# Linear attention: who takes a chunk's four score banks out of PSUM

## The chip, the cores and the metric

The kernel runs on one core of a Trainium2 chip. The core has five engines that run their own instruction streams and meet at semaphores: TensorE (PE in the rows; its weight loads are PEld), VectorE (DVE), ScalarE (ACT), GpSimd (POOL) and SyncE (SP, which issues DMAs). In this kernel TensorE writes its results to eight PSUM banks; VectorE and ScalarE take them out, and GpSimd works on SBUF. The metric is the device time of one execution in microseconds, median of the timed runs.

## The reference

The program has two attention layers with an MoE layer behind each. The change is in the first one, a linear attention over x of shape (4, 512, 256), 16 heads of 16, chunks of positions with a running state:

```python
q = (q @ fq1_w.T + fq1_b) * (q @ fq2_w.T + fq2_b)
k = (k @ fk1_w.T + fk1_b) * (k @ fk2_w.T + fk2_b)
kv = cumulative sum over chunks of k.T @ v, shifted by one chunk
inter = q @ kv                                  # what came before the chunk
s = where(tril(ones), q @ k.T, 0)               # scores inside the chunk
intra = s @ v
o = inter + intra
o = o * rsqrt(mean(o * o) + EPS) * norm_w
return o @ wo.T
```

The result does not depend on the chunk length; the kernel uses chunks of 128 positions.

## The kernel before

The kernel is written instruction by instruction: each engine has its program, and the order on an engine is the order in the code. The first layer's loop runs over four batches (0 to 3), and in each over four chunks (0 to 3) of 128 positions. For one batch, `attention_a(b)` projects q, k and v, and then comes the chunk part, from about 30 to 49 us of the trace in batch 0 (88 to 112 in batch 1, 151 to 170 in batch 2, 210 to 229 in batch 3).

What a chunk c consists of:

- `scores(c)` on TensorE (L1643): 24 matmuls fill four PSUM banks (r = 0 to 3), each with 128 keys x 4 heads x 128 queries. Which banks these are, `SCORE_BANKS` says; from chunk 2 on they are banks of earlier chunks, so `scores(c)` waits until those are read.
- The banks go out to SBUF with the pairs that the mask excludes set to zero. VectorE multiplies banks 0 and 1 by a mask as it reads them (L1266, `s_st` counts them). ScalarE copies banks 2 and 3 as they are (L858, `s_ac`), and GpSimd then masks each in place (L671, an affine select, `s_am`).
- `state(n)` (L1656) adds k.T @ v into bank 5, and VectorE writes the masked state `kvm` (L1273, `state_out`). All three states of a batch are there before `state_products(1)`.
- `state_products(c)` (L1667) multiplies the state with q, and `products(c)` (L1677, 32 matmuls, `s_pv`) adds scores @ v to the same bank. `products(c)` waits for all four banks to be out and masked.
- VectorE copies the raw output (L1242, `outputs_raw`, `s_oc`). ScalarE squares it (L850), TensorE sums the squares (L1688), VectorE takes the reciprocal (L1281, L1284), ScalarE the square root (L815, `widen`), TensorE transposes the scales (L1696, `scales_turned`, `s_bc`), VectorE multiplies (L1249, `scaled`, `s_on`).
- When chunk 3 is through, the output projection starts (the L1596 matmuls on `w_o`).

The order on TensorE is `scores(2)`, `products(1)`, `scales_turned(0)`, `state_products(2)`, `squares_summed(1)`, `scores(3)`, `products(2)`, `scales_turned(1)`, `state_products(3)`, and so on. `state_products(c)` waits for `scaled(c-2)`, since the two use the same bank. Banks 2 and 3 of a chunk go to the same SBUF tiles in every chunk, so their copies wait until `products(c-1)` has read the tiles; banks 0 and 1 alternate between two pairs of tiles and need only `products(c-2)`. Between these, ScalarE and VectorE split weights for later stages into high and low parts (L793, L1073), ScalarE first. In batch 1 a tile that takes scores of an odd chunk is also the source of a long DMA fill, whose end (`l_fill`) VectorE awaits before chunk 1, and GpSimd issues scatter DMAs (L662) between its masks.

Of the kernel before, what the change touches and what calls it, by code (L numbers as in the profile page):

```python
# [7 lines left out]
ALU = mybir.AluOpType  # L8
# [8 lines left out]
P = 128  # L17
# [115 lines left out]
def build(nc, x_in, wqk, wv_t, wo_t, fmap, vecs, qkv_t, out_t, rows_b, gu_t, down_t, consts, sel_in, out):  # L133
    ctx = ExitStack()
    with ctx:
# [277 lines left out]
        s_st = sem("s_st")  # L413
        s_ac = sem("s_ac")
# [229 lines left out]
        def _(pool):  # L644
# [20 lines left out]
            def attention_a(b):  # L665
                def masks(c):

                    for r in (2, 3):
                        pool.wait_ge(s_ac, 8 * b + 2 * c + r - 1)
                        part = scores_at(b, c, r).rearrange("p (h c) -> p h c", h=4)  # L670
                        nc.gpsimd.affine_select(part, part, [[0, 4], [1, P]], ALU.is_ge, 0.0, 0, -1).then_inc(s_am, 1)  # L671

                if b > 1:
                    rows_out(b - 1)
                for c in range(T):
                    masks(c)
                    if b == 1:
                        if c == 0:
                            pool.wait_ge(l_fill, 48)
                        rows_out(0, (2 * c, 2 * c + 2))  # L680
# [101 lines left out]
        def _(act):  # L782
# [14 lines left out]
            def attention_a(b):  # L797
                def split_qk_hi(n, half, is_q):

                    act.wait_ge(s_qk, 4 * b + n)  # L800
                    if not is_q:
                        nc.scalar.copy(ks[:, 0, half, :], qk[:, half, :]).then_inc(s_sph, 1)
                    else:
                        for odd in range(2):
                            nc.scalar.activation(qs[:, 0, half, odd, :], qk[:, 2 + half, :], ACT.Copy,
                                                 scale=cst[:, C_EVEN + odd:C_EVEN + odd + 1]).then_inc(s_sph, 1)

                def widen(c):

                    act.wait_ge(s_im, 4 * b + c + 1)  # L810
                    if c == 0:
                        act.wait_ge(s_spl, 6 * b + 6)
                    if c >= 2:
                        act.wait_ge(s_bc, 4 * b + c - 1)
                    nc.scalar.activation(wide_at(c).rearrange("p (h d) -> p h d", d=DK),  # L815
                                         inv_ms[:, c % 2, :, None].broadcast_to([P, H, DK]), ACT.Sqrt).then_inc(s_wd, 1)

                def high_out(c):

                    act.wait_ge(s_on, 4 * b + c + 1)  # L820
                    cols = slice(c * P, (c + 1) * P)
                    nc.scalar.copy(xt[:, 0, :, cols], on[:, :, cols]).then_inc(s_onh, 1)

                for j in range(4):
                    act.wait_ge(s_pj, 4 * b + j + 1)
                    if j >= 2:
                        act.wait_ge(s_qk, 4 * b + j - 1)
                    nc.scalar.activation(work[:, j % 2, :], bank[:, (2 * j + 2) % 8, :], ACT.Identity,
                                         bias=vec[:, (V_Q1, V_Q1, V_K1, V_K1)[j]:(V_Q1, V_Q1, V_K1, V_K1)[j] + 1]
                                         ).then_inc(s_tmp, 1)  # L830
                    if j >= 1:
                        split_qk_hi(j, (j - 1) % 2, j - 1 < 2)
                    for i in BESIDE[b, j]:
                        high_part(i)
                split_qk_hi(4, 1, False)
                for t in range(T):
                    act.wait_ge(s_vp, 2 * b + t // 2 + 1)
                    nc.scalar.copy(v_at(t, 0, H), bank[:, 2 + t // 2, (t % 2) * D:(t % 2 + 1) * D].rearrange(
                        "p (n a e) -> p n a e", a=2, e=DK)).then_inc(s_vs, 1)
                for i in range(2):  # L840
                    act.wait_ge(s_kt, 2 * b + i + 1)
                    nc.scalar.copy(ktok[:, :, i * P:(i + 1) * P], bank[:, 4 + i, :].rearrange("p (t n) -> p t n", t=T)
                                   ).then_inc(s_ktok, 1)
                nc.scalar.activation(spare[:, :], cst[:, C_ONE:C_ONE + 1], ACT.Sqrt)
                def squares(c):

                    act.wait_ge(s_oc, 4 * b + c + 1)
                    if c:
                        act.wait_ge(s_qm, T * b + c)
                    nc.scalar.activation(sq.rearrange("p (k l) -> p k l", k=KD), on[:, :, c * P:(c + 1) * P], ACT.Square  # L850
                                         ).then_inc(s_sq, 1)

                def scores_out(c, r):

                    act.wait_ge(s_sc, 4 * b + c + 1)
                    if c:
                        act.wait_ge(s_pv, 4 * b + c)
                    nc.scalar.copy(scores_at(b, c, r), bank[:, SCORE_BANKS[c][r], :]).then_inc(s_ac, 1)  # L858

                scores_out(0, 2)  # L860
                scores_out(0, 3)
                for i in BESIDE[b, 4]:
                    high_part(i)
                scores_out(1, 2)
                squares(0)
                scores_out(1, 3)
                widen(0)
                scores_out(2, 2)
                squares(1)
                scores_out(2, 3)  # L870
                high_out(0)
                widen(1)
                scores_out(3, 2)
                squares(2)
                scores_out(3, 3)
                high_out(1)
                widen(2)
                squares(3)
                high_out(2)
                widen(3)  # L880
                high_out(3)
# [159 lines left out]
        def _(dve):  # L1041
# [183 lines left out]
            def attention_a(b):  # L1225
# [34 lines left out]
                def scores_out(c):  # L1260

                    dve.wait_ge(s_sc, 4 * b + c + 1)
                    if c >= 2:
                        dve.wait_ge(s_pv, 4 * b + c - 1)
                    for r in range(2):
                        nc.vector.tensor_tensor(scores_at(b, c, r).rearrange("p (h c) -> p h c", h=4),  # L1266
                                                bank[:, SCORE_BANKS[c][r], :].rearrange("p (h c) -> p h c", h=4),
                                                tri[:, None, :].broadcast_to([P, 4, P]), ALU.mult).then_inc(s_st, 1)
# [302 lines left out]
        def _(pe):  # L1571
# [55 lines left out]
            def attention_a(b):  # L1627
                def scores(c):

                    if c == 0:  # L1630
                        pe.wait_ge(s_spl, 6 * b + 6)
                        pe.wait_ge(s_vs, T * b + T)
                    if c == 1:
                        pe.wait_ge(s_st, 8 * b + 2)
                    if c >= 2:
                        pe.wait_ge(s_ac, 8 * b + 2 * (c - 1))
                        pe.wait_ge(s_st, 8 * b + 2 * c)
                    cols = slice(c * P, (c + 1) * P)
                    for half in range(KD):
                        for n, (a, q) in enumerate(PASSES):  # L1640
                            for r in range(4):
                                part = slice(32 * r, 32 * r + 32)
                                ins = nc.tensor.matmul(bank[:, SCORE_BANKS[c][r], half * 2 * P:(half + 1) * 2 * P],  # L1643
                                                       ks[part, a, half, cols], qs[part, q, half, :, cols],
                                                       start=(n == 0), stop=(n == 2))
                    ins.then_inc(s_sc, 1)
# [22 lines left out]

                def products(c):  # L1670

                    pe.wait_ge(s_st, 8 * b + 2 * (c + 1))
                    pe.wait_ge(s_am, 8 * b + 2 * (c + 1))
                    for hp in range(4):
                        half, odd = hp // 2, hp % 2
                        for r in range(4):
                            ins = nc.tensor.matmul(bank[32 * r:32 * r + 32, 4 + c % 2, half * P:(half + 1) * P],  # L1677
                                                   vp[:, c, half * 4 + r, 2 * odd:2 * odd + 2, :],
                                                   scores_at(b, c, r)[:, hp * P:(hp + 1) * P],
                                                   start=(c == 0 and odd == 0), stop=(odd == 1), skip_group_check=True,  # L1680
                                                   tile_position=(0, 32 * r))
                    ins.then_inc(s_pv, 1)
# [498 lines left out]
```

## Time and profile before

| | |
|---|---|
| Median of 3 runs | 873.96 us (872.28 to 881.14) |
| The profiled execution's own time | 878.27 us, its span 876.5 us |
| PE busy | 765.7 us (87%) |
| DVE busy | 568.5 us (65%) |
| ACT busy | 405.2 us (46%) |
| POOL busy | 282.4 us (32%) |
| Granted TensorE clock, mean | 0.957 |

Busy shares are averages over stages that are bound by different things. In the chunk parts the engines hand small pieces to each other, and what counts there is which wait ends last. "PEclk" and the clock column of a stretch give the granted clock as a share of full speed, 1.00 for 2.4 GHz and 0.50 for 1.2 GHz.

### The profile page before, as it was taken

Reading aid. Unit: us, or ns where it says so; the run is one execution under the profiler, and the core shown is the slowest. Engines: PE = TensorE matmul, PEld = TensorE weight load, DVE = VectorE, ACT = ScalarE, POOL = GpSimd, SP = SyncE. Lnnn points to the kernel's source line nnn. Section 1 sums busy time; section 2 is a strip of 40 time slices with the busy share of each in tenths; the row PEclk is TensorE's granted clock in tenths of the full one; section 3 lists DMA queues with packets and bytes.
Section 4 is the critical chain, followed back from the end, with each engine's and each line's share of the span. In section 5 each row is a group of like instructions: output and inputs, shape, how many; then the busy total and the mean of one; then the engine's idle time right before and its main releaser. Section 6 shows DMA issues by size and latency. Waiting matters only on the chain.

```text
span 876.5 us, 16827 instructions
## 1 busy us (share of the span) xinstructions
PE 765.7 (87%) x5616; PEld 565.0 (64%) x5616; DVE 568.5 (65%) x1722; ACT 405.2 (46%) x908; POOL 282.4 (32%) x389
## 2 busy tenths in 40 slices
PE   6889899899889999888899898988898988899970
PEld 5768668677667888654457444844475445799860
DVE  5677577676665666468657872877487736555535
ACT  3655446447424555226634552537354532255531
POOL 2110513214242444214513442345225312334432
PEclk9999799999989999989999998999999999899995
DMA  9999303004013333325004510272015201434328
GB/s 274 284 284 291 118 14 98 2 4 143 13 62 91 110 111 110 115 64 178 25 1 127 181 30 1 62 225 53 1 40 139 64 2 35 129 110 122 111 68 286
DMA packets 61451, 91.58 MB, mean 104 GB/s; under 512 B 8120, under 2 KB 46008, under 8 KB 61368
## 3 DMA queue, kind: packets, MB, share of 16 engines
q1 hardware_dynamic: 54168, 71.23, 28.2%
q0 software_dynamic: 6816, 18.75, 6.6%
q8 instruction: 48, 0.79, 0.4%
q10 hardware_dynamic: 384, 0.52, 0.3%
q14 instruction: 35, 0.29, 0.1%
HBM read 36.60 MB, written 41.29 MB: 89 GB/s over the span
## 4 chain that ended last, share of the span: by engine, by line
PE 51%; DVE 11%; ACT 4%; DMA 3%; issue 3%; POOL 0%; SPq 0%; DVEq 0%; ACTq 0%
PE bank L1829 9%; PE bank L1849 7%; PE bank L1590 7%; PE bank L2012 5%; PE bank L1610 4%; PE bank L1937 3%; PE bank L1780 3%; PE bank L1992 2%; PE bank L1839 2%; PE bank L1897 2%; PE bank L1819 2%; DMA yg<-ytd 1%; DMA big<-ks 1%; DVE mx L1450 1%; PE bank L1970 1%
## 5 line engine op out<-in xcount | busy, mean ns | idle before, releaser
L696 POOL DMA_INDIRECT ytd<-ys,ydest x78 | 75.1, 962 | 132.9 <-ACT ys L928 129.8
L1829 PE MATMUL bank<-w_ex,xT 128*128 x468 | 94.7, 337 | 3.6 <-DVE xT L1385 2.0
L662 POOL DMA_INDIRECT xsd<-xf,sidx x64 | 63.6, 994 | 91.0 <-DVE sidx L1164 72.2
L1829 PEld LDWEIGHTS bank<-w_ex,xT 128*128 128x128 f32 x468 | 73.2, 188 | 9.6 <-issue 8.6
L1610 PE MATMUL bank<-ident 128*128 128x512 bf16 x318 | 79.0, 387 | 0.0
L1590 PE MATMUL bank<-xt,w_sg 128*128 128x512 f32 x288 | 74.1, 407 | 4.6 <-ACT xt L787 4.6
L1849 PE MATMUL bank<-w_ex,hT 88*128 x468 | 75.8, 298 | 2.7 <-ACT hT L921 2.2
L1849 PEld LDWEIGHTS bank<-w_ex,hT 88*128 88x128 f32 x468 | 60.4, 189 | 11.5 <-issue 9.9
L1590 PEld LDWEIGHTS bank<-xt,w_sg 128*128 128x128 f32 x288 | 53.1, 192 | 20.3 <-ACT xt L787 5.6
L650 POOL TENSOR_TENSOR rstd<-vl,cst 128x2 f32<-128x2 f32 x32 | 24.3, 759 | 126.7 <-DVE vl L1050 126.7
L1390 DVE TENSOR_TENSOR hT<-bank,hT 88x256 fp32r<-88x256 f32 x78 | 32.8, 421 | 44.7 <-ACT hT L921 44.7
L971 ACT ACTIVATE work<-bank 128x512 f32<-128x512 f32 (+1 forms) x96 | 45.2, 526 | 25.4 <-PE bank L1992 25.4
L1780 PE MATMUL bank<-w_sd,big 128*128 128x256 f32 x288 | 44.0, 310 | 8.0 <-DVE big L1347 8.0
L671 POOL TENSOR_SCALAR_AFFINE_SELECT work<-work 128x512 f32<-128x512 f32 x32 | 20.2, 638 | 93.3 <-ACT work L858 93.3
L1992 PE MATMUL bank<-big 64*128 64x512 f32 (+3 forms) x256 | 42.3, 367 | 8.7 <-ACT qk L971 5.5
L787 ACT CAST xt<-bank 128x512 fp32r<-128x512 f32 x32 | 17.2, 590 | 69.8 <-PE bank L1578 69.2
L936 ACT ACTIVATE work<-bank 128x176 f32<-128x176 f32 x78 | 24.8, 318 | 51.7 <-PE bank L1829 51.5
L1610 PEld LDWEIGHTS bank<-ident 128*128 128x128 bf16 x318 | 28.5, 99 | 31.0 <-issue 3.0
L1411 DVE TENSOR_TENSOR work<-bank,work 128x176 f32<-128x176 f32 x78 | 26.6, 341 | 32.9 <-ACT work L936 32.9
L928 ACT COPY ys<-bank 128x256 f32<-128x256 f32 x78 | 29.1, 373 | 39.7 <-PE bank L1849 39.7
L1897 PE MATMUL bank<-ident,neg 128*128 128x128 bf16 (+1 forms) x192 | 35.6, 243 | 12.5 <-DVE mx L1451 4.5
L1780 PEld LDWEIGHTS bank<-w_sd,big 128*128 128x128 f32 x288 | 40.7, 213 | 9.0 <-DVE big L1347 8.4
(234 smaller groups left out, 1847.2 us busy)
## 6 DMA issues: line engine op xcount, KB each, us to landing
xsd<-rowb SPq DMA_DIRECT2D x3, 5590.0 KB, 46.6
xg<-xsd SPq DMA_DIRECT2D x78, 130.0 KB, 2.2
yg<-ytd SPq DMA_DIRECT2D x5, 1024.0 KB, 6.9
big<-edge SPq DMA_DIRECT2D x32, 128.0 KB, 3.0
big<-xt SPq DMA_DIRECT2D x64, 64.0 KB, 2.1
big<-ks SPq DMA_DIRECT2D x56, 64.0 KB, 2.1
xd<-xb SPq DMA_DIRECT2D x6, 512.0 KB, 3.2
ex_raw<-in_gu_t SPq DMA_DIRECT2D x16, 176.0 KB
```

The costliest lines, as they stand in the source:

```text
L662: pool.indirect_dma_start(xsd, bass.IndirectOffsetOnAxis(sidx[:, n % 2, j, t:t + 1], 0), xf[:, t, :], None).then_inc(l_sc, 16)
L696: pool.indirect_dma_start(ytd, bass.IndirectOffsetOnAxis(ydest[:, j:j + 1], 0), ys[:, j % NYS, :], None).then_inc(l_ys[j % NYS], 16)
L971: nc.scalar.activation(probs_at(tau, a)[:, c:c + n], bank[:, NQB + (tau * NJ + y) % NKB, 0:n], ACT.Exp, scale=DK ** -0.5).then_inc(s_e, 1)
L1390: nc.vector.tensor_tensor(hT[0:IH, j % 2, 1], bank[0:IH, 4 + j % 2, 0:2 * P].rearrange("p (i n) -> p i n", i=2), hT[0:IH, j % 2, 0].bitcas ...
L1590: ins = nc.tensor.matmul(dst, weight(a, k), xt[:, c, k, :], start=(n == 0), stop=(n == 3 * KD - 1))
L1610: nc.tensor.matmul(bank[:, o, :], ident16[:, :], ident16[:, None, :].broadcast_to([P, 4, P]), start=True, stop=True, skip_group_check=True)
L1780: ins = nc.tensor.matmul(bank[:, t // 2, (t % 2) * D:(t % 2 + 1) * D], hs[:, 2 * i + a, t * P:(t + 1) * P], w_sd[:, c, i, :], start=(i == ...
L1829: ins = nc.tensor.matmul(bank[:, 2 + j % 2, 0:2 * I], xT[:, j % 2, a, k, :], w_ex[:, bass.ds(w + (c * KD + k) * 2 * I, 2 * I)], start=(n = ...
L1849: ins = nc.tensor.matmul(bank[:, 6 + j % 2, 0:D], hT[0:IH, j % 2, a, i, :], w_ex[0:IH, bass.ds(w + GU_W + (c * 2 + i) * D, D)], start=(n = ...
L1897: nc.tensor.matmul(bank[:, o, c:c + n * P].rearrange("p (n c) -> p n c", n=n), neg16[:, :], ident16[:, None, :].broadcast_to([P, n, P]), s ...
L1992: ins = nc.tensor.matmul(bank[:, o[a], c:c + L - kb * P], stack[part, tau % NSL, 0, kb * P:(kb + 1) * P], stack[part, tau % NSL, 1, kb * P ...
L2012: ins = nc.tensor.matmul(bank[row:row + 32, 7, kb * P:L], vp[:, kb, 2 * u + odd, 2 * a:2 * a + 2, :], probs_at(odd, place)[:, c0 + c:c0 + ...
```

## The change

VectorE now takes banks 0, 1 and 2 of each chunk, masking as it reads; ScalarE copies bank 3 alone, and GpSimd masks that one. VectorE waits for `products(c-1)` before bank 2, as ScalarE had done. The counts that TensorE waits for are adapted; its own order is unchanged.

```diff
             def attention_a(b):
                 def masks(c):
 
-                    for r in (2, 3):
-                        pool.wait_ge(s_ac, 8 * b + 2 * c + r - 1)
-                        part = scores_at(b, c, r).rearrange("p (h c) -> p h c", h=4)
-                        nc.gpsimd.affine_select(part, part, [[0, 4], [1, P]], ALU.is_ge, 0.0, 0, -1).then_inc(s_am, 1)
+                    pool.wait_ge(s_ac, 4 * b + c + 1)
+                    part = scores_at(b, c, 3).rearrange("p (h c) -> p h c", h=4)
+                    nc.gpsimd.affine_select(part, part, [[0, 4], [1, P]], ALU.is_ge, 0.0, 0, -1).then_inc(s_am, 1)
...
-                scores_out(0, 2)
                 scores_out(0, 3)
                 for i in BESIDE[b, 4]:
                     high_part(i)
-                scores_out(1, 2)
                 squares(0)
                 scores_out(1, 3)
                 widen(0)
-                scores_out(2, 2)
                 squares(1)
                 scores_out(2, 3)
                 high_out(0)
                 widen(1)
-                scores_out(3, 2)
                 squares(2)
                 scores_out(3, 3)
...
                     if c >= 2:
                         dve.wait_ge(s_pv, 4 * b + c - 1)
-                    for r in range(2):
+                    for r in range(3):
+                        if c and r == 2:
+                            dve.wait_ge(s_pv, 4 * b + c)
...
                     if c == 1:
-                        pe.wait_ge(s_st, 8 * b + 2)
+                        pe.wait_ge(s_st, 12 * b + 2)
                     if c >= 2:
-                        pe.wait_ge(s_ac, 8 * b + 2 * (c - 1))
-                        pe.wait_ge(s_st, 8 * b + 2 * c)
+                        pe.wait_ge(s_ac, 4 * b + c - 1)
+                        pe.wait_ge(s_st, 12 * b + 3 * (c - 1) + 2)
...
                 def products(c):
 
-                    pe.wait_ge(s_st, 8 * b + 2 * (c + 1))
-                    pe.wait_ge(s_am, 8 * b + 2 * (c + 1))
+                    pe.wait_ge(s_st, 12 * b + 3 * (c + 1))
+                    pe.wait_ge(s_am, 4 * b + c + 1)
```

On VectorE, from chunk 1 of batch 0 to the scaling in chunk 2, the order before is this (`qk` and `xf` are the SBUF tiles of banks 0 and 1 in an odd chunk, `work` those of the other banks, `kvm` the state, `xn` the raw output):

```order
L1266 TENSOR_TENSOR qk<-bank,cst 128x512 [waits s_sc]
L1266 TENSOR_TENSOR xf<-bank,cst 128x512
L1273 TENSOR_TENSOR kvm<-bank,cst 128x256 [waits s_kv]
L1242 COPY xn<-bank 128x2x128 [waits s_pv]
L1281 TENSOR_SCALAR ms<-bank 128x16 [waits s_qm]
L1284 RECIPROCAL inv_ms<-ms 128x16 [waits s_me]
L1266 TENSOR_TENSOR work<-bank,cst 128x512 [waits s_pv,s_sc]
L1266 TENSOR_TENSOR work<-bank,cst 128x512
L1242 COPY xn<-bank 128x2x128 [waits s_pv]
L1249 TENSOR_TENSOR xn<-xn,bank 128x2x128 [waits s_oc,s_bc]
```

and with the change:

```order
L1263 TENSOR_TENSOR qk<-bank,cst 128x512 [waits s_sc]
L1263 TENSOR_TENSOR xf<-bank,cst 128x512
L1263 TENSOR_TENSOR work<-bank,cst 128x512 [waits s_pv]
L1270 TENSOR_TENSOR kvm<-bank,cst 128x256 [waits s_kv]
L1237 COPY xn<-bank 128x2x128 [waits s_pv]
L1278 TENSOR_SCALAR ms<-bank 128x16 [waits s_qm]
L1281 RECIPROCAL inv_ms<-ms 128x16 [waits s_me]
L1263 TENSOR_TENSOR work<-bank,cst 128x512 [waits s_pv,s_sc]
L1263 TENSOR_TENSOR work<-bank,cst 128x512
L1263 TENSOR_TENSOR work<-bank,cst 128x512 [waits s_pv]
L1237 COPY xn<-bank 128x2x128 [waits s_pv]
L1244 TENSOR_TENSOR xn<-xn,bank 128x2x128 [waits s_oc,s_bc]
```

A third L1263 (the new number of L1266) that waits for `s_pv` now stands ahead of the state write in chunk 1, and ahead of the raw output and the scaling in chunk 2. In chunk 0 a third one stands ahead of the first state write in the same way.

On ScalarE, from the weight split of batch 0 to the end of chunk 2, before (L858 a bank copy, L850 squares, L815 square root):

```order
L793 CAST w_sd<-sd_raw 128x768 [waits l_pc6]
L858 COPY work<-bank 128x512 [waits s_pv,s_sc]
L850 ACTIVATE work<-xn 128x256 [waits s_oc]
L858 COPY work<-bank 128x512 [waits s_pv,s_sc]
L815 ACTIVATE qk<-inv_ms 128x256 [waits s_spl,s_im]
L858 COPY work<-bank 128x512 [waits s_pv,s_sc]
L850 ACTIVATE work<-xn 128x256 [waits s_qm,s_oc]
L858 COPY work<-bank 128x512 [waits s_pv,s_sc]
```

and with the change (L857, L849, L814):

```order
L792 CAST w_sd<-sd_raw 128x768 [waits l_pc6]
L849 ACTIVATE work<-xn 128x256 [waits s_oc]
L857 COPY work<-bank 128x512 [waits s_pv,s_sc]
L814 ACTIVATE qk<-inv_ms 128x256 [waits s_spl,s_im]
L849 ACTIVATE work<-xn 128x256 [waits s_qm,s_oc]
L857 COPY work<-bank 128x512 [waits s_pv,s_sc]
```

The copy ahead of the squares is gone; the one left stands behind the squares, which wait for `s_oc`, the raw output that VectorE writes.

## Rows read from the trace of the kernel before

**Rows 1.** The page: busy time by engine, granted clock in 40 slices

```profile
PE 765.7 (87%) x5616; PEld 565.0 (64%) x5616; DVE 568.5 (65%) x1722; ACT 405.2 (46%) x908; POOL 282.4 (32%) x389
...
PEclk9999799999989999989999998999999999899995
```

**Rows 2.** Waits of PE, 28 to 232 us: for whom, total, times, longest

```profile
PE bank L1667 <- DVE xn L1249: 5.8, 8, 0.8
PE bank L1667 <- DVE kvm L1273: 3.4, 4, 1.1
...
PE bank L1677 <- POOL work L671: 1.5, 6, 0.3
```

**Rows 3.** Line L1266: count, ns min/median/max, starts, shape

```profile
L1266 DVE TENSOR_TENSOR work<-bank,cst x16: 680/686/692, 30.9 to 219.6; 128x512 f32<-128x512 f32 x16
```

**Rows 4.** Timeline, batch 0, chunk 2: start, length, engine, line [idle before]

```profile
39.12 1.29 DVE L1266 TENSOR_TENSOR work<-bank,cst 128x512 f32<-128x512 f32 x2 [0.46 <-PE bank L1643]
...
40.21 0.59 ACT L858 COPY work<-bank 128x512 f32<-128x512 f32 x1 [1.09 <-PE bank L1677]
40.33 0.41 DVE L1242 COPY xn<-bank 128x256 f32<-128x256 f32 x1
40.66 0.41 DVE L1249 TENSOR_TENSOR xn<-xn,bank 128x256 f32<-128x256 f32 x1
40.78 0.42 ACT L850 ACTIVATE work<-xn 128x256 f32<-128x256 f32 x1
...
41.10 0.57 ACT L858 COPY work<-bank 128x512 f32<-128x512 f32 x1
...
41.22 0.68 PE L1667 MATMUL bank<-qk,kvm 128*128 128x128 f32 x4 [0.76 <-DVE xn L1249]
...
41.73 0.64 POOL L671 TENSOR_SCALAR_AFFINE_SELECT work<-work 128x512 f32<-128x512 f32 x1 [0.23 <-ACT work L858]
```

**Rows 5.** Timeline, batch 0, chunks 0 and 1

```profile
32.08 1.06 ACT L858 COPY work<-bank 128x512 f32<-128x512 f32 x2
...
33.02 0.84 ACT L793 CAST w_sd<-sd_raw 128x768 fp32r<-128x768 f32 x1
...
33.90 0.96 DVE L1073 TENSOR_TENSOR w_sd<-sd_raw,w_sd 128x768 fp32r<-128x768 f32 x1 [1.36 <-ACT w_sd L793]
...
34.10 1.08 PE L1677 MATMUL bank<-work,vp 128*32 128x128 f32 x32 [0.21 <-POOL work L671]
...
35.10 0.68 DVE L1266 TENSOR_TENSOR qk<-bank,cst 128x512 f32<-128x512 f32 x1
...
36.77 0.71 PE L1667 MATMUL bank<-qk,kvm 128*128 128x128 f32 x4 [0.81 <-DVE kvm L1273]
```

**Rows 6.** Timeline, batch 3, chunks 0 and 1

```profile
213.61 0.71 PE L1656 MATMUL bank<-vp,xn 128*128 128x128 f32 x4
...
214.68 0.41 DVE L1273 TENSOR_TENSOR kvm<-bank,cst 128x256 f32<-128x256 f32 x1
```

**Rows 7.** Timeline, batch 1, chunks 1 and 2

```profile
93.69 0.69 DVE L1266 TENSOR_TENSOR qk<-bank,cst 128x512 f32<-128x512 f32 x1 [0.23 <-DMA xsd<-rowb]
...
95.36 0.71 PE L1667 MATMUL bank<-qk,kvm 128*128 128x128 f32 x4 [1.14 <-DVE kvm L1273]
...
99.79 0.42 DVE L1242 COPY xn<-bank 128x256 f32<-128x256 f32 x1 [0.79 <-PE bank L1677]
...
100.39 0.42 DVE L1249 TENSOR_TENSOR xn<-xn,bank 128x256 f32<-128x256 f32 x1 [0.17 <-PE bank L1696]
```

**Rows 8.** Stretches: length, busy PE, PEld, DVE, ACT, POOL, clock, DMA

```profile
39.01:47.81 8.80, 7.11 (x147) 5.85 (x143) 5.51 (x14) 4.47 (x11) 2.55 (x4) 1.00 1.06 292
97.80:111.35 13.55, 12.34 (x143) 9.99 (x143) 5.74 (x14) 4.20 (x10) 8.36 (x10) 0.50 0.21 73
218.90:227.72 8.82, 7.01 (x147) 5.78 (x143) 5.52 (x14) 4.49 (x11) 2.55 (x4) 1.00 0.01 2
92.97:97.80 4.83, 2.95 (x38) 2.38 (x37) 2.95 (x9) 1.89 (x4) 3.37 (x4) 0.98 0.42 118
```

## The prediction

> **What bounds the kernel now.** I read the page first, then the waits of TensorE, then the timeline of the stage that is changed. TensorE is busy 87% of the span, VectorE 65%, and the granted clock is near full except in short dips [rows 1]. So the program as a whole is TensorE's, and an edit of the other engines counts only where TensorE waits for them. Between 28 and 232 us, which holds all four chunk parts, TensorE waited 5.8 us for the scaled output (8 waits, the first matmuls of `state_products(2)` and `(3)` in each batch) and 3.4 us for the state write (4 waits, `state_products(1)`), both written by VectorE; for GpSimd's masks it waited 1.5 us in all [rows 2]. The path through a chunk is therefore VectorE's line, not the copy and mask of banks 2 and 3.
>
> The timeline of chunk 2 shows why [rows 4]. VectorE's two bank reads start at 39.12 and 39.73, and the raw output starts at 40.33, at once behind them; the scaling follows at 40.66 and `state_products(2)` at 41.22, after 0.76 us of waiting. At 40.21, meanwhile, ScalarE starts its copy of bank 2, which no one on this path needs. The mask of bank 3 starts at 41.73 while TensorE still has squares and scores ahead of the products.
>
> **The change, part by part.** One VectorE bank read costs (40.33 - 39.12) / 2 = 0.61 us of its line [rows 4]; its own duration is 0.69 us [rows 3], the upper bound. The lower bound is 0, if VectorE had idle time there.
>
> *Chunks 2 and 3, at full clock.* The new read needs the same `s_pv` as the raw output. The raw output starts at once behind the second read [rows 4], so there is no idle time between them to put the third in: it starts at 40.33, and the raw output, the scaling and `state_products` all come 0.61 us later. ScalarE's squares start at 40.78, behind its copy of bank 2 and the raw output alike; with the copy gone they wait for the raw output only, which is 0.61 us later. So the copy of bank 3 and its mask move back by 0.61 us as well, and freeing ScalarE gives nothing. Nor does one mask of 0.64 us less on GpSimd, or batch 1's scatter issues coming that much earlier, beyond the 1.5 us that masks cost TensorE. Per batch 2 x 0.61 = +1.22 us, in batches 0, 2 and 3.
>
> *Chunk 1.* Here the third read stands ahead of the last state write, which `state_products(1)` waits for (36.77, after 0.81 us) [rows 5]: +0.61 us. The added wait for `s_pv` costs nothing in it: `products(0)` is through at 34.10 + 1.08 = 35.18, before the second read ends; behind it on VectorE stand that state write and the raw output.
>
> *Chunk 0, the gain.* ScalarE's two copies and the weight split behind them start at 32.08 and 33.02, so a copy takes (33.02 - 32.08) / 2 = 0.47 us. VectorE's low part starts at 33.90 after 1.36 us of waiting for that split, and the reads of chunk 1 follow it [rows 5]: all of it comes 0.47 us earlier. The third read of chunk 0 lies in those 1.36 us, and so do the 0.61 us by which it pushes the first state write; I price that at 0 (if this cover were too short, up to 0.61). `products(0)`, which waits 0.21 us for the mask, starts that much earlier. In batch 3 the low part is shorter: the next state write (214.68) cannot come before `state(1)` ends at 213.61 + 0.71 = 214.32, so the gain is about 0.28 us [rows 6].
>
> *Batch 1.* VectorE waits there for the DMA fill until 93.69, and had been idle for 0.23 us [rows 7]. That end is not moved. Of what batch 0 hands over, 0.23 + 0.47 (batch 1's own gain) = 0.70 us are absorbed. Chunk 1 then costs 0.61. Chunks 2 and 3 run at half clock [rows 8]: the raw output starts at 99.79 and the scaling only at 100.39, since it waits for the transposed scales. With the third read at 99.79 the raw output starts at 100.40 and the scaling 0.33 us behind it (40.33 to 40.66 in rows 4, so [rows 4, 7]), at 100.73: +0.34 us each.
>
> Sum: batch 0 -0.47 + 0.61 + 1.22 = 1.36; batch 1 -0.70 + 0.61 + 0.68 = 0.59; batch 2 like batch 0, 1.36; batch 3 -0.28 + 0.61 + 1.22 = 1.55. Together **+4.9 us**. Behind each chunk part TensorE goes straight on, so nothing takes this back.
>
> *The clock.* From the start of `products(1)` to the output projection batches 0 and 3 need 8.80 and 8.82 us at clock 1.00; the same work takes 13.55 us in batch 1 at 0.50, 4.75 us more [rows 8]. Ahead of this fall TensorE was busy 2.95 of 4.83 us, and it had waited 1.14 us in one piece [rows 7, 8]. With the change the waits of 0.76 us become 1.37. The 0.81 us of chunk 1 becomes 0.81 + 0.14 (its net delay, 0.61 - 0.47) + 0.21 (`products(0)` and what follows it end earlier) = 1.16 us [rows 4, 5]. None is shorter than the one ahead of that fall. Batches 0, 2 and 3 have three such waits each. The price is unknown: 0 if the clock holds, 3 x 4.75 = 14.2 us if it falls in all of them ahead of chunk 1's products. I take one fall half way through, 4.75 / 2 = 2.4 us, because the work between the waits is the same dense work that kept the clock up so far, and three falls would need three coincidences.
>
> The Trainium skill, "TensorE: Matmul & The Clock Gate", in "A second HAM failure mode: psum-queue depth-cycling", says that frequent short idles between groups of matmuls make the clock swing between its levels; this speaks against the change, and batch 1's fall agrees. By it the sum would lie toward the upper end.
>
> The forecast is 4.9 + 2.4 = **+7.3 us**. The sum is made in an execution of 878.27 us; I carry it to the median of the runs, 873.96, which gives **881.3 us**.
>
> **Rivals.**
>
> *A, the clock holds in batches 0, 2 and 3.* For it: nine waits of up to 0.81 us there left it up [rows 2, 4, 5]. Against it: the waits get longer than the one of batch 1. Result 873.96 + 4.9 = 878.9 us. The same page, in "Why this matters for your kernels", asks only that long idle gaps between bursts be avoided; by that rule it would be this case. Batch 1's fall behind a wait of 1.14 us speaks against that reading.
>
> *B, it falls in two or all three.* 4.9 + 9.5 to 14.2: 888 to 893 us. For it: the three batches look alike. Against it: the time of the fall against the chunks differs from batch to batch.
>
> *C, the third read is hidden.* It would have to be that the raw output is not what starts the chain; the gain of chunk 0 and the three reads then nearly cancel: 873 to 875 us. Against it the rows of chunk 2, gapless on VectorE.
>
> *D, faster.* Place: the products, waiting for banks 2 and 3 to go through ScalarE and GpSimd. If that were the path, one copy and one mask less would give back at most the 1.5 us of waits for masks [rows 2]; TensorE would be denser, and batch 1's clock might hold, another 4.75 us: 873.96 - 6.3 = 867.7 us. It decides if the new read costs VectorE's line less than about 0.05 us a chunk. Against it: only 1.5 of the 10.7 us of these waits go to masks.
>
> **How the numbers follow.** Forecast (one fall in part) 0.42, A 0.28, B 0.17, C 0.08, D 0.05. The range runs from 876.5 (A with the reads at two thirds of their price) to 891 (into B); C, D and the top of B are left out, less than 0.2. A measurement of this kernel can tell about 1%, 8.7 us, from no change. Slower by over 1% means above 882.7: B, and somewhat over half of the forecast's case (its fall lying early), 0.40. Faster by over 1% is below 865.2, the end of D: 0.03. Within 1%: 0.57.
>
> **What would show it.** In the changed kernel's timeline of batch 0: three VectorE reads back to back in chunk 2 and the raw output 1.8 us behind the first, not 1.21. TensorE's waits for L1249's successor near 1.37 us each, their sum near 5.8 + 8 x 0.61 less what the slow clock hides, and its waits for masks still small. The first low part behind chunk 0 0.47 us earlier. From `products(1)` to the output projection 10.0 us where the clock is 1.00, more where it falls. The forecast is wrong if those stretches stay at 8.8 us, or if the clock is low in all four.

## The result and the profile after

The changed kernel takes 890.67 us in the median of 4 runs (885.59 to 892.08), the kernel before 877.43 us in the same comparison (4 runs, 872.28 to 881.14): a ratio of 1.0143, with a 95% interval of 1.0087 to 1.0198. It is slower, by 13.2 us between the medians and as much between the spans of the two profiled executions (889.7 and 876.5). The ratios here and below leave out runs that lie over 1.5% above the fastest of their kernel; the medians beside them are of all runs.

The page of the changed kernel, busy time by engine and granted clock in 40 slices, answers to [rows 1]:

```profile
PE 777.2 (87%) x5616; PEld 572.4 (64%) x5616; DVE 576.8 (65%) x1738; ACT 396.5 (45%) x892; POOL 271.7 (31%) x373
...
PEclk9999889799999999989989998999899999899995
```

VectorE gained 16 instructions and 8.3 us, ScalarE and GpSimd lost 16 each and 8.7 and 10.7 us. TensorE executes the same instructions and is busy 11.5 us longer: its clock was lower, 0.942 against 0.957 in the mean.

Waits of TensorE in the chunk parts (who for whom, us in total, times, longest), against [rows 2]:

```profile
PE bank L1664 <- DVE xn L1244: 9.1, 8, 1.4
PE bank L1664 <- DVE kvm L1270: 5.0, 4, 1.4
```

5.8 us have become 9.1 and 3.4 have become 5.0, 4.9 us more together. Waits for masks have gone from 1.5 us to 0.3. The timeline of chunk 3 of batch 0, where the clock was full, answers to [rows 4] (start, length, engine, line, operation, idle time before):

```profile
44.51 0.69 DVE L1263 TENSOR_TENSOR qk<-bank,cst 128x512 f32<-128x512 f32 x1 [0.47 <-PE bank L1640]
45.12 0.68 DVE L1263 TENSOR_TENSOR xf<-bank,cst 128x512 f32<-128x512 f32 x1
...
45.71 0.68 DVE L1263 TENSOR_TENSOR work<-bank,cst 128x512 f32<-128x512 f32 x1
46.31 0.42 DVE L1237 COPY xn<-bank 128x256 f32<-128x256 f32 x1
46.64 0.41 DVE L1244 TENSOR_TENSOR xn<-xn,bank 128x256 f32<-128x256 f32 x1
46.76 0.42 ACT L849 ACTIVATE work<-xn 128x256 f32<-128x256 f32 x1 [2.27 <-DVE xn L1237]
...
47.20 0.81 PE L1664 MATMUL bank<-qk,kvm 128*128 128x128 f32 x4 [1.36 <-DVE xn L1244]
```

VectorE makes three reads back to back, and the raw output (L1237) 1.80 us behind the first read instead of 1.21. The state products wait 1.36 us instead of 0.76. ScalarE had been idle for 2.27 us when the squares could start, so its freed time went nowhere. In chunks 0 and 1 of batch 0:

```profile
33.06 0.96 DVE L1068 TENSOR_TENSOR w_sd<-sd_raw,w_sd 128x768 fp32r<-128x768 f32 x1 [0.27 <-ACT w_sd L792]
...
36.53 0.71 PE L1664 MATMUL bank<-qk,kvm 128*128 128x128 f32 x4 [1.33 <-DVE kvm L1270]
```

The low part waits 0.27 us for ScalarE instead of 1.36 [rows 5].

The stretches from `products(1)` to the output projection, batches 0 to 3 (length, busy time of PE, PEld, DVE, ACT, POOL, granted clock, DMA), answer to [rows 8]:

```profile
39.01:50.62 11.61, 9.15 (x146) 7.24 (x143) 6.60 (x16) 3.22 (x8) 1.27 (x2) 0.79 1.07 268
101.47:114.43 12.96, 10.81 (x147) 8.53 (x143) 6.68 (x16) 3.22 (x8) 6.24 (x8) 0.63 0.15 52
164.58:178.65 14.07, 12.21 (x146) 9.89 (x143) 6.51 (x16) 3.34 (x9) 1.27 (x2) 0.51 0.01 3
227.43:238.35 10.92, 7.92 (x146) 6.51 (x143) 6.51 (x16) 3.33 (x9) 1.27 (x2) 0.91 0.01 3
```

None is at full clock. Before, three of four were, at 8.80 to 8.82 us. The fall in batch 1, which the kernel before had too, came later here: 12.96 us against 13.55. So there are two losses, the waits and the clock, and what is to be settled is whether the clock fell because of the waits.

### The profile page after: what moved, and what is told of

Same layout as the page of the kernel before. It is cut to its first block, busy times and chain, and to the rows that moved or that the text cites. A ratio compares the mean times of both kernels' runs of the same rounds, so it can differ in the third digit from the quotient of the medians.

```text
span 889.7 us, 16799 instructions
## 1 busy us (share of the span) xinstructions
PE 777.2 (87%) x5616; PEld 572.4 (64%) x5616; DVE 576.8 (65%) x1738; ACT 396.5 (45%) x892; POOL 271.7 (31%) x373
## 4 chain that ended last, share of the span: by engine, by line
PE 50%; DVE 11%; ACT 4%; DMA 3%; issue 3%; POOL 0%; SPq 0%; DVEq 0%; ACTq 0%
PE bank L1826 9%; PE bank L1846 7%; PE bank L1587 7%; PE bank L2009 5%; PE bank L1607 4%; PE bank L1934 3%; PE bank L1777 2%; PE bank L1989 2%; PE bank L1836 2%; PE bank L1894 2%; PE bank L1816 2%; DMA yg<-ytd 1%; DVE mx L1447 1%; DMA big<-ks 1%; PE bank L1967 1%
## 5 line engine op out<-in xcount | busy, mean ns | idle before, releaser
L2009 PE MATMUL bank<-work,vp 128*32 128x512 f32 (+3 forms) x256 | 47.0, 483 | 0.0
L1445 DVE TENSOR_REDUCE mx<-bank 128x1 f32<-128x512 f32 x64 | 41.1, 684 | 7.4 <-PE bank L1934 5.7
```

What stands on the lines that cost most here:

```text
L1445: nc.vector.tensor_reduce(mx[:, n, 3:4], src, AX_X, ALU.max).then_inc(s_xf, 1)
L2009: ins = nc.tensor.matmul(bank[row:row + 32, 7, kb * P:L], vp[:, kb, 2 * u + odd, 2 * a:2 * a + 2, :], probs_at(odd, place)[:, c0 + c:c0 + ...
```

## The experiments

**Theory.** VectorE's line through a chunk is one bank read longer; TensorE waits for it; and those longer waits make the clock fall. **Rival 1:** the clock's falls are chance and have nothing to do with the waits. **Rival 2:** the path is bank 3's, over ScalarE and GpSimd, pushed back behind the raw output. **Rival 3:** VectorE has too much to do, wherever the third read stands.

The clock differs from one execution to the next. To compare it I use low-clock time, 2 x (1 - mean granted clock) x span of a run, which is the time spent at 1.2 GHz if there are two levels. In 29 runs of the kernel before on one chip a line through span against low-clock time rises by 0.38 us per us (correlation 0.96): most of the spread of a kernel's runs is this. Two kernels are compared "at equal low-clock time" by fitting such a line to all their runs of one group of timings, with one slope and an offset between them; the offset is given with its 95% interval.

### The waits filled, the line left long

```diff
                 state(2)
+                unread(2, 4)
                 state_products(1)
...
                 scales_turned(0)
+                unread(0, 5)
                 state_products(2)
...
                 scales_turned(1)
+                unread(6, 5)
                 state_products(3)
```

> The changed kernel, with 4, 5 and 5 idle-filling matmuls (128x512 bf16, result not read, into a bank that is free then) ahead of state_products(1), (2) and (3). They take about 0.21 us each at full clock, so 0.85 and 1.07 us, less than the waits of 1.33 and 1.36 us of the changed kernel. Theory (VectorE's line is 0.61 us longer a chunk, and the longer waits let the clock fall): VectorE's line is as long as in the changed kernel, the clock stays at 1.00 in batches 0, 2 and 3, products(1) to output projection takes 10.0 us there instead of 11.6, 14.1 and 10.9; the whole lands near the kernel before + 1 to + 6 us, 5 to 10 us under the changed kernel. Rival 1 (the clock's falls have nothing to do with these waits): low stretches as many as in the changed kernel and the time the same or later by the filling. Rival 2 (path through ScalarE and GpSimd): same as rival 1.

`unread(o, n)` issues n matmuls into bank o whose result nobody reads.

Measured: 879.71 us (12 runs) beside 873.48 for the kernel before (29 runs), ratio 1.0075 (1.0040 to 1.0110). Two of the four stretches from `products(1)` to the output projection, and TensorE's waits:

```profile
98.85:108.86 10.01, 9.16 (x157) 6.69 (x153) 6.35 (x16) 3.33 (x9) 5.97 (x7) 1.00 0.16 55
157.88:167.88 10.00, 9.16 (x157) 6.69 (x153) 6.35 (x16) 3.33 (x9) 1.27 (x2) 1.00 0.00 0
```

```profile
PE bank L1664 <- DVE xn L1244: 2.3, 8, 0.3
PE bank L1664 <- DVE kvm L1270: 1.4, 3, 0.6
```

All four take 10.00 or 10.01 us at clock 1.00, against a forecast of 10.0. VectorE's line is as long as in the changed kernel, only TensorE no longer stands still, and the median low-clock time is 62 us, against 66 in the kernel before and, with the long line and no filling, 97 (the version with bank 3 ahead of the squares, below) and 97 to 100 (the changed kernel, in its two comparisons). The profiles put the difference in the changed stage: from `scores(0)` to the output projection, over four batches, low-clock time is 32 us in the changed kernel's first profile and 0 here, and in the rest of the span 71 and 63 us. Rival 1 falls: with the waits filled the falls in the chunk parts are gone, and nothing else was changed. The time is at the upper end of what I had expected, 6.2 us over the kernel before; the next experiment shows of what it is made up.

### The kernel before, with filling

Its edit is the same with 3 matmuls at each of the three places.

> The kernel before, with 3 such matmuls (0.64 us) ahead of state_products(1), (2), (3), inside its waits of 0.76 to 1.14 us. Theory: batches 0, 2, 3 stay at 8.8 us from products(1) to the output projection, batch 1 may stay at full clock and then gives back up to 4.75 us: 0 to 5 us under the kernel before. Against the changed kernel with filling it shows the cost of VectorE's line alone, 4.9 us (up to 5.4 if batch 1 is at full clock in both). Rival 1: batch 1 at half clock as before, no gain.

Measured: 875.84 us (12 runs), ratio 1.0015 (0.9985 to 1.0045). The gain of up to 5 us did not come, though batch 1 is at full clock in its profile:

```profile
98.46:107.27 8.81, 8.30 (x152) 6.30 (x149) 5.51 (x14) 4.48 (x11) 7.22 (x9) 1.00 0.18 63
```

The median low-clock time is 65 us, against 66 without filling. If the fall in batch 1 that [rows 8] shows came in most executions of the kernel before, filling should have lowered this; so it seems not to be typical, though only one execution without filling was profiled. Between the two filled kernels, all at full clock, lies the price of VectorE's line: 10.01 - 8.81 = 1.20 us for chunks 2 and 3 of a batch, as forecast (1.22). In time the two are 3.9 us apart in the median and 5.1 (+- 0.9) at equal low-clock time, against a forecast of 4.9 to 5.4: this is what the longer line costs when the clock plays no part. Filling has a price of its own: at equal low-clock time the kernel before is 1.9 us (+- 0.7) slower with it. Line and filling together are the 7.0 us (+- 0.6) by which the first filled kernel lies above the kernel before at equal low-clock time. In batch 0 the profile shows something else, a stop in the middle of `products(2)` for which no engine is named:

```profile
45.02 0.38 PE L1677 MATMUL bank<-work,vp 128*32 128x128 f32 x2 [1.38 <-issue]
```

The first filled kernel and the kernels without filling have no such stop of over 0.2 us; it came again in two filled versions below (0.4 and 1.2 us, batch 0). What it is, no run here tells. It may be part of why filling gave nothing.

### The third read moved behind the raw output

```diff
-                    for r in range(3):
-                        if c and r == 2:
-                            dve.wait_ge(s_pv, 4 * b + c)
+                    for r in range(2):
+                        score_out(c, r)
...
                 outputs_raw(0)
+                score_out(1, 2)
                 mean_squares(0)
...
                 scaled(0)
+                score_out(2, 2)
                 mean_squares(1)
...
                 scaled(1)
+                score_out(3, 2)
                 low_out(0)
```

(`score_out(c, 2)` is the read with its wait for `s_pv`; in chunk 0 it stands behind the first state write.)

> The changed kernel, with VectorE's third bank read moved behind the raw output and the scaling (chunk 0: behind the first state write; chunk 1: behind the last state write and the raw output). No filling. Theory: the waits ahead of state_products are back at 0.76 us in chunks 2 and 3, products(1) to output projection is back at 8.8 us, the clock falls as rarely as before: within 3 us of the kernel before, chunk 0's gain of 0.47 us a batch kept. Rival 2 (the mask path decides, freed ScalarE gives gain): products come earlier than in the kernel before, so under 8.8 us. Rival 3 (VectorE's total work decides, not the place): as slow as the changed kernel.

Measured: 870.79 us (10 runs), ratio 0.9966 (0.9937 to 0.9994) to the kernel before. Chunk 3 of batch 0:

```profile
43.79 0.41 DVE L1237 COPY xn<-bank 128x256 f32<-128x256 f32 x1
44.12 0.41 DVE L1244 TENSOR_TENSOR xn<-xn,bank 128x256 f32<-128x256 f32 x1
...
44.45 0.68 DVE L1259 TENSOR_TENSOR work<-bank,cst 128x512 f32<-128x512 f32 x1
44.56 0.57 ACT L857 COPY work<-bank 128x512 f32<-128x512 f32 x1
44.68 0.68 PE L1672 MATMUL bank<-qk,kvm 128*128 128x128 f32 x4 [0.76 <-DVE xn L1244]
...
45.20 0.77 POOL L670 TENSOR_SCALAR_AFFINE_SELECT work<-work 128x512 f32<-128x512 f32 x1 [3.45 <-ACT work L857]
...
46.11 0.27 PE L1682 MATMUL bank<-qk,vp 128*32 128x128 f32 x1 [0.40 <-POOL work L670]
```

The same instructions on the same engines, in another place: the state products wait 0.76 us again, the third read (44.45) runs beside TensorE. The whole loss of the changed kernel is gone, and its gain stays: from `scores(0)` to `products(1)` batches 0 to 3 take 8.70, 9.16, 8.57 and 8.40 us, against 9.18, 10.18, 9.05 and 8.58 before. (In batch 1 the filled kernel before took 9.64 us, so some 0.5 of the 1.02 us there are this gain; the profile of [rows 7] has a wait for the DMA fill that these two lack.) Rival 3 falls. The median low-clock time is 61 us with no matmul added, so what brought it down in the first experiment was the end of the long waits, not something else that filling does. At equal low-clock time this version is 0.9 us (+- 0.6) faster than the kernel before. From `products(1)` on each batch takes 8.93 us at full clock, 0.12 more than before:

```profile
153.61:162.54 8.93, 7.01 (x147) 5.78 (x143) 6.36 (x16) 3.33 (x9) 1.40 (x2) 1.00 0.02 4
```

The last row of the timeline shows why: the mask of bank 3 now ends last.

### Bank 3's copy ahead of the squares, the third read as in the changed kernel

```diff
-                squares(1)
                 scores_out(2, 3)
+                squares(1)
```

(the same in chunks 1 and 3)

> The changed kernel, with ScalarE's copy of bank 3 ahead of the squares in chunks 1 to 3, so that it no longer waits for VectorE's raw output behind the third read. Theory: nothing comes back, since state_products waits for VectorE's scaling: 10.0 us from products(1) to output projection at full clock, time within 3 us of the changed kernel, apart from where the clock falls. Rival 2 (what costs is bank 3's copy and mask, pushed back behind the raw output): most of the loss comes back, waits ahead of the products vanish, time within 3 us of the kernel before.

Measured: 888.67 us (4 runs), ratio 1.0162 (1.0104 to 1.0220); nothing came back. Chunk 2 of batch 0:

```profile
40.12 0.59 ACT L857 COPY work<-bank 128x512 f32<-128x512 f32 x1 [1.10 <-PE bank L1674]
40.77 0.64 POOL L670 TENSOR_SCALAR_AFFINE_SELECT work<-work 128x512 f32<-128x512 f32 x1 [4.65 <-ACT work L857]
40.84 0.41 DVE L1237 COPY xn<-bank 128x256 f32<-128x256 f32 x1
...
41.73 0.68 PE L1664 MATMUL bank<-qk,kvm 128*128 128x128 f32 x4 [1.36 <-DVE xn L1244]
```

Bank 3 is copied before the raw output is even read, and TensorE still waits 1.36 us, for VectorE. Rival 2 falls. This kernel was timed in one group with 29 runs of the kernel before and has the changed kernel's waits, so it splits the loss: the span is 886.9 against 871.7 us in the median, 15.2 more; low-clock time is 96.7 against 66.2, 30.5 more, which at 0.38 is 11.6 us. About 3.6 are left for the longer line (3.5 +- 1.5 at equal low-clock time). That is less than the 4.9 us by which the waits grew and the 5.1 between the filled kernels; a wait partly covered by a slow clock would explain it, but the interval is wide.

### The changed kernel again

> The changed kernel again, timed beside the others of this group. Theory: its low-clock time is about 30 us longer than that of the kernel before and this makes two thirds of the loss; 885 to 892 us. Rival 1 (its many low stretches were chance): the low-clock time comes down to that of the kernel before and the time to about +5 us.

Measured, in a second group of timings: 892.27 us (6 runs) beside 881.49 (29 runs), ratio 1.0116 (1.0064 to 1.0168); low-clock time 100 against 79 us. Its profile, from `products(1)` on, batches 0 to 3:

```profile
40.02:51.02 11.00, 8.09 (x146) 6.66 (x143) 6.49 (x16) 3.33 (x9) 1.27 (x2) 0.89 1.07 258
102.57:113.74 11.17, 8.52 (x146) 6.83 (x143) 6.44 (x16) 3.33 (x9) 5.94 (x7) 0.85 0.14 49
162.74:173.74 11.00, 8.01 (x146) 6.59 (x143) 6.49 (x16) 3.33 (x9) 1.27 (x2) 0.90 0.01 4
223.35:235.03 11.68, 9.11 (x146) 7.26 (x143) 6.59 (x16) 3.22 (x8) 1.27 (x2) 0.79 0.01 3
```

Batch 3 ahead of that, from `scores(0)` on, and its first wait for the state write:

```profile
214.17:223.35 9.18, 7.37 (x125) 5.96 (x125) 6.12 (x13) 4.37 (x9) 1.27 (x2) 0.96 0.09 29
...
220.82 0.71 PE L1664 MATMUL bank<-qk,kvm 128*128 128x128 f32 x4 [0.99 <-DVE kvm L1270]
```

Again no stretch at full clock, but other places and lengths than in its first profile (0.79, 0.63, 0.51, 0.91). In the three profiles with the long waits unfilled (the changed kernel twice, and the version above) all twelve of these stretches are below full clock. In the five profiles of kernels whose state products wait as in the kernel before (that kernel, the late read, and three below) 17 of 20 are at 1.00; the other three are all in batch 1, where TensorE had waited 1.1, 6.1 and 6.4 us for the state write. That it falls is a property of the kernel; when, of the execution. The chunk parts hold 14 us of low-clock time in this profile, against 32 in the first. In batch 3 the clock had already fallen when `products(1)` began, behind a wait of 0.99 us, so the 1.14 us of [rows 7] are no border.

The kernel before is 8 us slower in this group than in the first. Part of that may be the DMA fill of batch 1, which ends late in the other three profiles of this group (next experiment) and in none of the first; this profile has no such wait.

### VectorE takes three banks in chunk 0 only

```diff
-                    for r in (2, 3):
+                    for r in (2, 3) if c else (3,):
...
-                scores_out(0, 2)
                 scores_out(0, 3)
...
-                    for r in range(2):
+                    for r in range(2 if c else 3):
```

(edits to the kernel before; the semaphore counts follow)

> VectorE takes three banks out only in chunk 0; chunks 1 to 3 as in the kernel before. Theory: scores(0) to products(1) is 0.47 us shorter in batches 0 and 2, 0.28 in batch 3, products(1) to output projection stays 8.8 us at full clock: 1 to 3 us under the kernel before. Rival 3 (more work on VectorE costs wherever it stands): at or above the kernel before.

Measured: 880.50 us (12 runs) beside 881.49, ratio 0.9966 (0.9930 to 1.0001), at the edge of what these runs tell. By rows the gain is there; batch 2, from `scores(0)` to `products(1)` and from there on:

```profile
152.62:161.19 8.57, 7.08 (x125) 5.75 (x125) 5.73 (x12) 5.25 (x10) 1.91 (x3) 1.00 0.01 3
161.19:169.98 8.79, 7.00 (x147) 5.78 (x143) 5.52 (x14) 4.46 (x11) 2.54 (x4) 1.00 0.01 4
```

8.57 against 9.05 us, 0.48 less (forecast 0.47), in batch 3 8.41 against 8.58, 0.17 less (forecast 0.28). In batch 1 the fill ends late in this execution and hides everything ahead of it:

```profile
98.33 0.69 DVE L1265 TENSOR_TENSOR qk<-bank,cst 128x512 f32<-128x512 f32 x1 [5.18 <-DMA xsd<-rowb]
```

5.18 us of waiting, against 0.23 in [rows 7].

### Half a bank more on VectorE, waits filled

```diff
                         if c and r == 2:
                             dve.wait_ge(s_pv, 4 * b + c)
+                            nc.vector.tensor_tensor(work[:, 4, D:2 * D]..., bank[:, SCORE_BANKS[c][r], 0:D]...,
+                                                    tri[:, None, :].broadcast_to([P, 2, P]), ALU.mult)
```

> The changed kernel with filling (5, 6 and 6 matmuls), and in chunks 1 to 3 one more VectorE read, of half a bank (128x256, 0.33 us of VectorE's line), ahead of the third; its result goes to a tile that nobody reads. Theory: products(1) to output projection 10.01 + 2 x 0.33 = 10.67 us in each batch at full clock, scores(0) to products(1) 0.33 us longer than with filling alone: 12 x 0.33 = 4.0 us over the changed kernel with filling. Rival (VectorE has room ahead of the raw output): under half of that.

Measured: 888.59 us (10 runs), ratio 1.0090 (1.0055 to 1.0125). Batches 2 and 3 from `products(1)` on:

```profile
164.79:175.44 10.65, 9.59 (x158) 6.88 (x155) 7.00 (x18) 3.33 (x9) 1.27 (x2) 1.00 0.01 2
224.57:235.23 10.66, 9.60 (x159) 6.89 (x155) 7.01 (x18) 3.33 (x9) 1.27 (x2) 1.00 0.01 2
```

10.65 and 10.66, forecast 10.67: 8.8, 10.0, 10.65 for none, one and one and a half reads ahead of the raw output. So VectorE has no room there. Batches 0 and 1 were longer (11.2 and 11.3 us), batch 1 with its clock down. The filled kernel without the half read ran in the other group of timings, so the medians can't be set side by side. By the ratios to the kernel before, 1.0090 and 1.0075, the half read costs some 1.3 us where 4.0 was forecast; the intervals of +- 0.0035 allow either, so the price is confirmed by the rows of batches 2 and 3 and not by the time.

### Third read late and bank 3 ahead of the squares

The two moves above together, no filling.

> The changed kernel with the third VectorE read behind the raw output and the scaling, and ScalarE's copy of bank 3 ahead of the squares, without filling. The late read alone gave 8.93 us from products(1) to output projection, against 8.81 before; if the 0.12 us were bank 3's mask, this gives 8.6 to 8.8 us, and the time is at or up to 1 us under that of the late read alone, 2 to 4 us under the kernel before. Rival (the 0.12 us are the third read itself, awaited by the last products): 8.93 us again.

> The version without filling once more, on the same chip as the one with filling. Theory: 2 to 5 us under the kernel before (first time: ratio 0.9944, interval 0.991 to 0.9977), low-clock time like that of the kernel before.

Measured: 880.59 us (12 runs) beside 881.49, ratio 0.9944 (0.9910 to 0.9977). This ratio rests on 7 of the 12 runs; the medians of all runs give 0.9990. The second time, on another chip: 870.59 us (12 runs) beside 873.30 (23 runs), ratio 0.9978 (0.9945 to 1.0011). From `products(1)` on, batches 2 and 3 of the second:

```profile
153.19:161.72 8.53, 7.00 (x146) 5.75 (x143) 6.40 (x16) 3.56 (x9) 1.27 (x2) 1.00 0.01 4
211.38:219.91 8.53, 6.99 (x147) 5.75 (x143) 6.40 (x16) 3.56 (x9) 1.27 (x2) 1.00 0.01 2
```

8.53, against 8.93 with the late read alone and 8.80 before: the 0.12 us were bank 3's mask, and 0.28 more lay behind it. By rows this is the shortest version, 0.28 + 0.48 us under the kernel before in a batch like batch 2, and some 14 us under the changed kernel (ratios 0.9978 and 1.0143 to the kernel before). One interval lies below 1, on few runs, and the other reaches 1. At equal low-clock time, with all runs, it is 1.8 us (+- 0.9) and 2.1 us (+- 0.8) faster than the kernel before: a small gain that both groups show.

### The same with filling

Its edit adds 3 filling matmuls at each of the three places.

> The third VectorE read behind the raw output and the scaling, ScalarE's copy of bank 3 ahead of the squares, and 3 filling matmuls ahead of each state_products. Theory: the same stretches as without filling (8.53 us from products(1) to output projection); with the waits ahead of state_products down to 0.1 us the clock may hold in batch 1 as well: 0 to 4 us under the version without filling. Against it: filling alone did not make the kernel before faster (ratio 1.0015, interval 0.9985 to 1.0045), so it may be the same or up to 2 us slower.

Measured: 874.36 us (12 runs), ratio 1.0006 (0.9974 to 1.0039), not better than without; low-clock time 68 against 63 us. The stretches at full clock are 8.53 us as well, and batch 0 has 9.94, with a stop of 1.2 us that names no engine. Where the waits are 0.76 us there is no loss for filling to cure.

## Why the prediction was right or wrong

**VectorE's line: right for chunks 2 and 3, to hundredths.** 0.61 us a read was forecast; the rows show a raw output 1.80 instead of 1.21 us behind the first read, waits of 1.36 instead of 0.76, and 10.0 us from `products(1)` at full clock. The chunk 0 gain of 0.47 was 0.48 where nothing hid it, and in batch 3 0.17 instead of 0.28. That the freed ScalarE brings nothing was right. The sum of +4.9 us holds as well: 5.1 (+- 0.9) between the two filled kernels. One term was mis-sized: the wait ahead of `state_products(1)` in batch 0 was to grow to 1.16 us and grew to 1.33, since TensorE was through with `state(2)` 0.39 us earlier and not 0.21.

**Batch 1 at half clock, +0.34 a chunk: right in kind.** There the state products waited 0.60 us in the kernel before, and 0.94 in the changed one:

```profile
107.48 1.20 PE L1667 MATMUL bank<-qk,kvm 128*128 128x128 f32 x4 [0.60 <-DVE xn L1249]
110.44 1.20 PE L1664 MATMUL bank<-qk,kvm 128*128 128x128 f32 x4 [0.94 <-DVE xn L1244]
```

Which chunks that applies to was another matter: the clock fell in the other batches too.

**The clock: the step that failed.** The prediction named "if the clock is low in all four" as a sign that it is wrong, and that is what the rows show: 0.79, 0.63, 0.51 and 0.91. The step was this term of the sum: "I take one fall half way through, 4.75 / 2 = 2.4 us, because the work between the waits is the same dense work that kept the clock up so far, and three falls would need three coincidences." They needed none. No batch of the changed kernel stayed at full clock in either of its two profiles, and low-clock time grew by some 20 to 30 us a run, 8 to 12 us of loss at 0.38. I had a sign in hand and gave it too little weight: most of the new waits are longer than the one ahead of the only fall among the chunk parts. But I also read them too uniformly. In batch 3 the first wait was 0.59 us before and 0.99 after, not 0.81 and 1.16, so that batch has two waits above 1.14 us and not three; its clock fell all the same, in the repeat behind the wait of 0.99. Rival B, two or three falls and 888 to 893 us, is what happened, and I had given it 0.17 against 0.42. The measured 890.67 lies in the range only because the range reached into B; that the number fits is luck, not the mechanism of the forecast.

The rule in the Trainium skill about frequent short idles ("TensorE: Matmul & The Clock Gate", "A second HAM failure mode: psum-queue depth-cycling") agreed with the measurement: low stretches of many places and lengths. The other one, that only long gaps need be avoided ("Why this matters for your kernels"), would have left the clock up. The longest waits here are 1.4 us, and filling them brought the low-clock time from 97 us back to 62, so the measurement decides against it for a stage like this.

**The baseline.** I carried the sum to 873.96 us, the median of three; with a fourth run it is 877.43, and 873.3 to 881.5 in the later comparisons. Against 877.43 the rise is 13.2 us, where I had forecast 7.3. Of the 9.4 us by which 890.67 lies above the forecast of 881.3, 3.5 are this shift of the baseline and 5.9 the larger rise, for the most part the clock.

## What to carry to other kernels

Ask where moved work lands, not how busy the engine is. VectorE is idle 35% of the time, and still the read costs its full length where it lands ahead of the instruction that TensorE waits for, and nothing where it lands behind it: the change costs 13 us with the read in one place and gains 1 to 3 with it in another. When a change lengthens waits of TensorE that were harmless, don't price the clock as one coincidence: every place whose wait grows is another chance for a fall, and here all twelve stretches fell. To tell a wait's own cost from what it does to the clock, fill it with matmuls whose result nobody reads.

## What the runs showed of the hardware

- The spread of this kernel's runs, 868 to 880 us on one chip, is for the most part low-clock time (correlation 0.96 in 29 runs). Comparing runs at equal low-clock time tells 2 us apart where the ratio of the runs doesn't: the version with the late read and bank 3 first is 2.1 us (+- 0.8) faster in its second timing, while its ratio's interval reaches 1.0011.
- GpSimd's mask took 0.76 to 0.77 us instead of 0.64, once in each batch, where it ran beside a VectorE instruction that reads two SBUF tiles (45.20 in the third experiment; L1252, the low part of the output, ran from 45.05 to 45.46). With bank 3 ahead of the squares the two don't overlap, and the mask takes 0.63 to 0.64. The Trainium skill, "GPSIMD Engine Reference", "Specifications", says that GpSimd shares its SBUF interfaces with VectorE and is held up by VectorE instructions with two SBUF inputs; this row agrees.
- In three of the four kernels with filling TensorE stopped in batch 0 without a releaser, for 0.4, 1.2 and 1.4 us, at a time when the DMA engines were full (DMA share 1.04 to 1.06). The fourth had a share of 1.05 too and no stop, so a full DMA alone doesn't bring it; whether the two belong together was not tried.
